# A chunked delta-rule attention and its feed-forward part: 128 steps without a loop, channel-major output, paired feed-forward groups

**Trace summary.** How to read it: one execution, slowest core, us unless ns; L and a number is a source line. 1 busy time by engine, 2 the same in 40 slices (tenths; PEclk the granted TensorE clock), 3 DMA queues, 4 the chain that set the end, 5 groups by cost and what they waited for, 6 DMA issues and landing times. The chain is left out here.

```text
span 4941.8 us, 254781 instructions
## 1 busy us (share of the span) xinstructions
PE 4206.1 (85%) x111204; PEld 3059.1 (62%) x111204; DVE 3384.7 (68%) x6633; ACT 2204.1 (45%) x5640; POOL 1340.3 (27%) x2070
## 2 busy tenths in 40 slices
PE   5888888888888888888888888888888888886887
PEld 3666666666666666666666666666666666664444
DVE  4777777777777777767777777776777777772322
ACT  3544544445545454444544445444544544542110
POOL 1232232333323223233232323323233232330000
PEclk8999999999999999999999999999999999998988
DMA  1000000000000000000000000000000000001000
GB/s 32 8 9 9 9 9 9 10 6 9 8 9 9 9 9 9 9 6 9 9 8 9 9 9 9 9 9 6 9 8 10 9 9 9 9 5 52 9 9 9
DMA packets 71214, 51.45 MB, mean 10 GB/s; under 512 B 22864, under 2 KB 69072, under 8 KB 69968
## 3 DMA queue, kind: packets, MB, share of 16 engines
q1 hardware_dynamic: 69968, 33.63, 2.5%
HBM read 31.52 MB, written 2.10 MB: 7 GB/s over the span
## 5 line engine op out<-in xcount | busy, mean ns | idle before, releaser
L874 DVE SCALAR_TENSOR_TENSOR conv<-bank,conv_h,conv 128x510 f32<-128x510 f32 (+2 forms) x1152 | 856.6, 744 | 67.5 <-ACT conv L705 22.6
L409 PE MATMUL bank<-hT,w_qkv 128*128 128x512 f32 x1536 | 762.2, 620 | 7.1 <-DVE conv L874 6.2
L941 DVE TENSOR_TENSOR kq<-kq,totals 128x512 f32<-128x512 f32 (+1 forms) x768 | 528.3, 688 | 331.8 <-PE bank L451 331.8
L1077 POOL TENSOR_TENSOR totals<-totals 128x128 f32<-128x128 f32 (+4 forms) x640 | 182.5, 285 | 1899.3 <-PE bank L451 1899.3
L451 PE MATMUL bank<-kq,ksuf 128*32 128x32 f32 x23552 | 560.5, 208 | 112.6 <-issue 107.2
L1081 POOL TENSOR_TENSOR ksuf<-ksuf,totals 128x256 f32<-128x256 f32 (+1 forms) x768 | 530.9, 691 | 111.5 <-PE bank L451 111.2
L451 PEld LDWEIGHTS bank<-kq,ksuf 128*32 128x32 f32 x23552 | 445.4, 117 | 144.1 <-issue 118.4
L730 ACT ACTIVATE Pm_high<-bank 128x256 f32<-128x256 f32 x256 | 97.6, 381 | 957.7 <-PE bank L470 957.7
L962 DVE TENSOR_TENSOR X<-bank,X 128x256 f32<-128x256 f32 x768 | 324.8, 423 | 253.2 <-PE bank L485 223.4
L485 PEld LDWEIGHTS bank<-Pm_low,X 128*32 128x32 f32 x20480 | 241.7, 112 | 404.5 <-issue 332.0
L485 PE MATMUL bank<-Pm_low,X 128*32 128x16 f32 x20480 | 302.8, 186 | 167.7 <-issue 147.5
(11 more groups left out here) (159 smaller groups left out, 8080.9 us busy)
## 6 DMA issues: line engine op xcount, KB each, us to landing
w_qkv<-in_L_attn_wk SPq DMA_DIRECT2D x32, 128.0 KB, 2.3
w_qkv<-in_L_attn_wq SPq DMA_DIRECT2D x32, 128.0 KB, 3.1
w_qkv<-in_L_attn_wv SPq DMA_DIRECT2D x32, 128.0 KB, 3.3
w_o<-in_L_attn_wo SPq DMA_DIRECT2D x32, 128.0 KB, 2.0
w<-in_L_attn_w SPq DMA_DIRECT2D x3, 1024.0 KB, 7.2
y_sb<-in_L_attn_x SPq DMA_DIRECT2D x1, 2048.0 KB, 8.6
f_b<-in_L_attn_f_b SPq DMA_DIRECT2D x32, 64.0 KB, 3.1
g_b<-in_L_attn_g_b SPq DMA_DIRECT2D x32, 64.0 KB, 1.8
```

The costliest lines, as they stand in the source:

```text
L409: mm = pe.matmul(PJ[i % 2][:, :], w_qkv[:, i, k, :], hT[:, k, pair * COLS:(pair + 1) * COLS], start=(k == 0), stop=(k == KD - 1))
L874: op = dve.scalar_tensor_tensor(out=acc[:, :, back:], in0=src[:, :, :S - back], scalar=w, in1=acc[:, :, back:], op0=ALU.mult, op1=ALU.add)
L941: op = dve.tensor_tensor(view, view, tot.unsqueeze(1).unsqueeze(3).to_broadcast([P, 2, r, m]), ALU.mult)
L1077: pool.tensor_tensor(total(q, l + 1), tot[:, :, 0], tot[:, :, 1], ALU.mult).then_inc(total_up, 1)
```

**Timings so far.**

- time, median of 3 runs: 4942.7 us (4927.0 to 4955.4)
- the profiled execution's own time: 4943.65 us
- its span: 4941.8 us
- TensorE, matmuls busy: 4206.1 us (85%)
- VectorE busy: 3384.7 us (68%)
- ScalarE busy: 2204.1 us (45%)
- GpSimd busy: 1340.3 us (27%)
- mean granted TensorE clock: 0.942
- instructions: 254,781

**Computes.**

```python
h = _rmsnorm(x, norm1_w)
q = _short_conv(h @ wq, conv_q)          # k and v likewise; 4 taps, silu
g = -jnp.exp(A_log)[:, None] * jax.nn.softplus(h @ f_a @ f_b + dt_bias)
beta = jax.nn.sigmoid(h @ b_w)
# per head, over the tokens in order:
    St = St * jnp.exp(gt)[..., None]
    err = jnp.einsum('bhk,bhkv->bhv', kt, St)
    St = St + bt[..., None, None] * kt[..., None] * (vt - err)[..., None, :]
    ot = jnp.einsum('bhk,bhkv->bhv', qt, St)
gate = (h @ g_a @ g_b).reshape(bsz, seq, H, HD)
og = o * jax.nn.sigmoid(gate)
og = og * jax.lax.rsqrt(jnp.mean(og * og, axis=-1, keepdims=True) + EPS)
x = x + (og * onorm_w).reshape(bsz, seq, P) @ wo
h2 = _rmsnorm(x, norm2_w)
y = x + jax.nn.silu(h2 @ w1) * (h2 @ w3) @ w2
x = _layernorm(x_in + y)
x = _layernorm(x + second_feed_forward(x))   # gate_w, up_w, down_w with scales
```

**Modification.** The steps are laid out without a loop, from step -1 to step 129, with constants in the waits. The output is computed with channels on partitions: the gate and output products swap their operands, ScalarE squares all of z_T in one instruction, and TensorE adds the squares up with 16 small products against ones, at the place where the transposes stood. The norm's weight is multiplied into w_o once a head, and the root is applied by VectorE when the product is added to y_sb. In the feed-forward part two groups are worked through at once, phase by phase, with two buffers each for the inputs and results; the weights of the second phase are transposed between the first down products, and each weight has its own semaphore.

```diff
@@ -280,14 +280,12 @@
...
-    gate_th = sb("gate_th", [P, CH, HD])
-    z_tok = sb("z_tok", [P, CH, HD])
-    z_sq = sb("z_sq", [P, HD])
-    z_ssq = sb("z_ssq", [P, CH])
+    gate_th = sb("gate_th", [P, COLS])
+    z_T = sb("z_T", [P, COLS])
+    z_sq = sb("z_sq", [P, COLS])
+    w_on = sb("w_on", [P, D])
     f_arg = sb("f_arg", [P, CH])
     f_norm = sb("f_norm", [P, CH])
-    o_tok = sb("o_tok", [P, CH, HD])
-    o_T = sb("o_T", [P, COLS])
 
...
@@ -514,10 +512,8 @@
                 if j == 3:
                     need(pe, g_x, capped(PAIRS * (hd + 2) - 1))
                 pe.wait_ge(conv_ready[1], capped(t + 1))
-                for n in range(CH):
-                    c = pair * COLS + n * P
-                    mm = pe.matmul(PJ[1][:, chunk(n)], gaT[:, c:c + P], g_b[:, :], start=True, stop=True)
-                mm.then_inc(gate_mm, 1)
+                pe.matmul(PJ[1][:, :], g_b[:, :], gaT[:, pair * COLS:(pair + 1) * COLS], start=True, stop=True
+                          ).then_inc(gate_mm, 1)
 
             def turn_k(t, q):
                 pe.wait_ge(ks_up, 7 * t)
@@ -561,28 +557,30 @@
                 pe.wait_ge(u1_ready, t)
                 pe.wait_ge(bt_full, t)
                 for n in range(CH):
-                    mm = pe.matmul(MB[0][:, chunk(n)], BT[:, last, chunk(n)], u_tok[:, n, :], start=True, stop=(n % 2 == 0))
+                    mm = pe.matmul(MB[0][:, chunk(n)], u_tok[:, n, :], BT[:, last, chunk(n)], start=True, stop=(n % 2 == 0))
                     if n % 2:
-                        mm = pe.matmul(MB[0][:, chunk(n)], kq[:, last, 1, chunk(n)], state[:, n // 2, :],
+                        mm = pe.matmul(MB[0][:, chunk(n)], state[:, n // 2, :], kq[:, last, 1, chunk(n)],
                                        start=False, stop=True)
                 mm.then_inc(o_mm, 1)
 
-            def turn_o(t):
-                pe.wait_ge(o_ready, t - 1)
+            def z_sums(t):
+                pe.wait_ge(ssq_ready, t - 1)
                 pe.wait_ge(k_ready, capped(t))
                 for n in range(CH):
-                    mm = pe.transpose(MB[1][:, chunk(n)], o_tok[:, n, :], ident[:, :])
-                mm.then_inc(o_turned, 1)
+                    for b, rows in enumerate(blocks):
+                        mm = pe.matmul(MB[1][rows, n * GAP:(n + 1) * GAP], block_cols(z_sq, n, b), ones[:, :],
+                                       start=True, stop=True)
+                mm.then_inc(ssq_mm, 1)
 
             def output_product(t, j, hd, i):
                 if i == 0:
                     if j == 2:
-                        pe.wait_ge(wo_in, 16 * (hd + 1))
-                    pe.wait_ge(oT_ready, t - 1)
+                        pe.wait_ge(wo_scaled, hd + 1)
+                    pe.wait_ge(f_arg_ready, t - 1)
                 else:
                     pe.wait_ge(y_added, 2 * (t - 2) + 1)
                 for n in range(2):
-                    mm = pe.matmul(MB[1][:, n * D:(n + 1) * D], o_T[:, chunk(2 * i + n)], w_o[:, :],
+                    mm = pe.matmul(MB[1][:, n * D:(n + 1) * D], z_T[:, chunk(2 * i + n)], w_on[:, :],
                                    start=True, stop=True)
                 mm.then_inc(y_mm, 1)
 
@@ -615,7 +613,7 @@
                 if front:
                     project(1, t, j, g)
                 if outp:
-                    turn_o(t)
+                    z_sums(t)
                 if middle:
                     inverse_x(1, t, q)
                     pairs_level(3, t, q, j)
@@ -751,8 +749,7 @@
                     transposed_x(5, t - 1, o)
                     act.wait_ge(gate_mm, t)
                     need(act, z_ready, t - 1)
-                    act.activation(gate_th[:, :, :], PJ[1][:, :].rearrange("p (n v) -> p n v", n=CH), ACT.Tanh,
-                                   scale=0.5).then_inc(gate_ready, 1)
+                    act.activation(gate_th[:, :], PJ[1][:, :], ACT.Tanh, scale=0.5).then_inc(gate_ready, 1)
                 if front:
                     decay_of_step(t, j, g)
                 if back:
@@ -777,8 +774,10 @@
                     tanh(0, t)
                     last_tap(1, t, j, g)
                 if outp:
-                    act.wait_ge(o_turned, t - 1)
-                    act.activation(o_T[:, :], MB[1][:, :], ACT.Copy, scale=onorm[:, :]).then_inc(oT_ready, 1)
+                    if j == 2:
+                        act.wait_ge(wo_in, 16 * (hd + 1))
+                        need(act, y_mm, 2 * (t - 2))
+                        act.activation(w_on[:, :], w_o[:, :], ACT.Copy, scale=onorm[:, :]).then_inc(wo_scaled, 1)
                 if back:
                     act.wait_ge(s1_mm, t)
                     act.activation(state[:, :, :], MB[0][:, 0:2 * P].rearrange("p (b d) -> p b d", b=2), ACT.Copy
@@ -818,11 +817,7 @@
                 if back:
                     act.wait_ge(z_ready, t)
                     need(act, f_arg_ready, t - 1)
-                    for n in range(CH):
-                        sq = act.activation(z_sq[:, :], z_tok[:, n, :], ACT.Square, accum_out=z_ssq[:, n:n + 1])
-                        if n == CH - 1:
-                            sq.then_inc(ssq_ready, 1)
-                        act.drain()
+                    act.activation(z_sq[:, :], z_T[:, :], ACT.Square).then_inc(ssq_ready, 1)
                 if ahead:
                     decay_ln(g)
 
...
@@ -964,8 +959,13 @@
             def y_add(t, j, i):
                 tile = CH * ((j - 2) % 4) + 2 * i
                 dve.wait_ge(y_mm, 2 * (t - 2) + i + 1)
-                y = y_sb[:, tile:tile + 2, :]
-                dve.tensor_tensor(y, MB[1][:, :].rearrange("p (n d) -> p n d", n=2), y, ALU.add).then_inc(y_added, 1)
+                if i == 0:
+                    dve.wait_ge(f_ready, t - 1)
+                for n in range(2):
+                    y = y_sb[:, tile + n, :]
+                    op = dve.scalar_tensor_tensor(out=y, in0=MB[1][:, n * D:(n + 1) * D],
+                                                  scalar=f_norm[:, 2 * i + n:2 * i + n + 1], in1=y, op0=ALU.mult, op1=ALU.add)
+                op.then_inc(y_added, 1)
 
             def slot(t, j, hd, front=False, middle=False, back=False, outp=False, ahead=False):
                 q, o = j % 2, (j + 1) % 2
@@ -976,25 +976,22 @@
                     decay_bias(g)
                 if middle:
                     level(0, t, q, j)
-                if outp:
-                    dve.wait_ge(ssq_ready, t - 1)
-                    dve.scalar_tensor_tensor(out=f_arg[:, :], in0=z_ssq[:, :], scalar=1.0 / HD,
-                                             in1=sq_eps[:, (j - 2) % 4, :], op0=ALU.mult, op1=ALU.add
-                                             ).then_inc(f_arg_ready, 1)
                 if front and j == 3:
                     decay_soft(g)
                 if middle:
                     level(1, t, q, j)
+                if middle:
+                    x_update(0, t, q)
+                if front:
+                    taps(0, t)
+                if middle:
+                    level(2, t, q, j)
                 if outp:
-                    dve.wait_ge(f_ready, t - 1)
-                    dve.tensor_tensor(o_tok[:, :, :], z_tok[:, :, :],
-                                      f_norm[:, :].unsqueeze(2).to_broadcast([P, CH, HD]), ALU.mult).then_inc(o_ready, 1)
-                if middle:
-                    x_update(0, t, q)
-                if front:
-                    taps(0, t)
-                if middle:
-                    level(2, t, q, j)
+                    dve.wait_ge(ssq_mm, t - 1)
+                    dve.scalar_tensor_tensor(out=f_arg[:, :],
+                                             in0=MB[1][:, 0:CH * GAP].rearrange("p (n g) -> p n g", g=GAP)[:, :, 0],
+                                             scalar=1.0 / HD, in1=sq_eps[:, (j - 2) % 4, :], op0=ALU.mult, op1=ALU.add
+                                             ).then_inc(f_arg_ready, 1)
                 if front:
                     silu(0, t, ksuf[:, o, :])
                     taps(1, t, range(1, TAPS - 1))
...
@@ -1047,8 +1044,7 @@
                     dve.wait_ge(o_mm, t)
                     dve.wait_ge(gate_ready, t)
                     need(dve, ssq_ready, t - 1)
-                    dve.scalar_tensor_tensor(out=z_tok[:, :, :], in0=gate_th[:, :, :], scalar=1.0,
-                                             in1=MB[0][:, :].rearrange("p (n v) -> p n v", n=CH), op0=ALU.add,
+                    dve.scalar_tensor_tensor(out=z_T[:, :], in0=gate_th[:, :], scalar=1.0, in1=MB[0][:, :], op0=ALU.add,
                                              op1=ALU.mult).then_inc(z_ready, 1)
                 if front:
                     scaled_v(t, o)
...
@@ -1092,12 +1088,13 @@
                 eye = ident[:, :].unsqueeze(1).to_broadcast([P, CH, P])
                 if middle:
                     level(0, t, q)
+                if middle:
+                    level(1, t, q)
+                    level(2, t, q)
```

(284 more changed lines are left out.)

175 lines of the change are left out of this document (22 added, 153 removed).

**Effect.** Faster: a run takes 7.4% less time than it did.

| | before | after |
|---|---|---|
| time, median of 4 runs | 4943.0 us (4927.0 to 4955.4) | 4580.4 us (4563.1 to 4586.2) |
| the profiled execution's own time, its span | 4943.65, 4941.8 us | 4583.57, 4581.6 us |
| matmuls busy | 4206.1 us (85%) | 4045.4 us (88%) |
| mean granted TensorE clock | 0.942 | 0.982 |
| the feed-forward part starts at | 4486 us | 4250 us |

The ratio is 0.9262 (95% interval 0.9225 to 0.9299): faster by 363 us. By the two starts of the feed-forward part, the attention part gave 236 us of it and the feed-forward part the rest: 456 us before, 332 after.

A forecast was written before the change was run, and what follows sets the result against it. The prediction took TensorE to set the end through the 128 attention steps. Its terms, 155 (loop) + 25 (output layout) + 65 (feed-forward part) = 245 us off 4943, gave about 4700 us, range 4580 to 4840.

The forecast's parts named there:

- 155 us for the loop: Attention steps: laying them out without the loop saves 5 us in each of 31 passes, 155 us in all.
- 65 us for the feed-forward part: Feed-forward part: interleaved pairs cover most of 77.6 us TensorE idle time (before turning h, turning x, first weights), saving 65 us.
- That TensorE sets the end in the attention part, and that its idle time there is code: The 128 attention steps: TensorE sets the end; its idle time is mostly "issue", with no other engine awaited.
- Without the loop, 3.5 us a pass for the stop at the jump back: Where the attention loop goes back: TensorE waits 3.5 us at each pass, which goes without the loop.
- 1.5 us a pass for the clock behind it: Matmul groups after the loop goes back: they run slower, as at a lowered clock, estimated at 1.5 us more.
- That the stops inside runs stay: Stops inside runs of matmuls look like code arriving late, also occur outside the loop, and were left in.
- 25 us for the output layout: Attention steps: fewer transposes, a VectorE product and a ScalarE copy less, sixteen small matmuls more; 0.2 us a step, 25 us.
- Slower, if straight code arrives no faster than it is used, so that it stops for 2 us three times a step: Attention steps without a loop: such stops cost 512 us against the 245, ending near 5200 us; chance of slower 0.06.

**Why the prediction was right in its direction and too small.**

The main cause of the measured 363 us: TensorE, which sets the end, stands still less, and its clock is lowered less. An attention step of 34.34 us took 32.49: the stop where the loop jumps back (0.89 us a step) is gone, and TensorE was busy for 0.99 us less a step, as its time at the lower clock level fell from 3.17 to 0.94 us. In the feed-forward part its idle time fell by 90 us and its busy time by 34. Each of two edits alone shows its share: the attention steps without their loop took the kernel before from 4933 to 4717 us (215 us), and the paired feed-forward groups alone took it to 4814 us (119 us). The rest, about 29 us, is not clear of the intervals. The 215 us belong to the old output layout: in the changed kernel a loop put back cost nothing (4542 us against 4580), as its stop at the jump came back (0.90 us a step) but other stops for code fell by 1.51 us a step.

The forecast was 4700 us with a range from 4580 to 4840; the kernel took 4580.4 us, at the range's very edge (by the ratio, 4578 us, just outside). The direction was right, and so were the stop at the jump and the covered idle time. What failed is the size of two terms: 155 us for the loop measured 215, because what follows the jump was priced at 1.5 us a pass and cost 4.2; and 65 us for the feed-forward part measured 119, because idle time was counted from three rows only and the clock was put at nothing.

- *That TensorE sets the end in the attention part, and that its idle time there is code.* Right. Of 155 stops of over 0.6 us inside runs of equal matmuls after the change, 154 lie at one place of the code modulo 256 instructions, and 148 of the 149 between 200 and 4200 us end 1.2 to 1.6 us after a packet of 16 KB of code has landed: TensorE waits there, at the border of two blocks, for the next block of its code. These are the border stops below.
- *Without the loop, 3.5 us a pass for the stop at the jump back.* Right: it was 0.89 us a step, 3.6 us a pass of four steps, and it is gone without the loop.
- *1.5 us a pass for the clock behind it.* This step failed by size. With the steps laid out and nothing else changed, 1.04 us a step, 4.2 us a pass, went beside the jump's stop: 0.69 us of busy time and 0.35 us of other waits. I had read the groups right behind the jump and left out the rest of the pass. Before the change TensorE spent 3.17 us of each step at the lower clock level, with the loop gone 1.58 us. So the term was 215 us by the medians (236 by the two traces), not 155.
- *That the stops inside runs stay.* Right: with the old layout they took 1.82 us a step with and without the loop.
- *25 us for the output layout.* Not shown. Without a loop a step took 32.43 us with the old layout and 32.49 with the new, and the attention part ended at 4248.5 and 4248.8 us. The measured ratios of the single edits leave about 29 us for it, with an interval as large.
- *65 us for the feed-forward part.* Too small; this term was 119 us with this part changed alone, 124 in the whole change. The three rows that it was counted from gave 68 us, as forecast, but all idle time of TensorE ahead of its matmuls there fell from 102 to 12 us. And I had left out the clock: the same 996 matmuls were busy for 346 us at a granted clock of 0.86 before and for 312 us at 0.98 after, where TensorE no longer stops between phases. With the feed-forward part changed alone they were busy for 312 us at 0.97, so the clock's gain is this part's own.
- *Slower, if straight code arrives no faster than it is used, so that it stops for 2 us three times a step.* It did not happen: the border stops were 1.8 us a step in all. But the mechanism is real. With the loop put back the changed kernel took 4542 us, and with a loop of two heads 4484 us, faster than without a loop: the code without a loop has its borders at ever other places of a step and stops for 1.8 us a step; the loop of one head stopped at them for only 0.29 us.

That it is the place of the blocks was shown by moving them. With 32 idle matmuls at the top of each pass of the loop of one head in the changed kernel, it took 8.6% longer, against an estimated 0.6% for the matmuls themselves (0.9 us in each of 30 passes, by the duration of such a group); border stops rose from 0.29 to 3.48 us a step, and the gain over the old layout in its loop was gone (4928 us, converted by the ratio, against 4814). With 20 idle matmuls in the kernel before, it became 2.8% faster. So the loop of the changed layout sat well, and that of the kernel before, which stopped as long as straight code (1.82 us a step), could sit better. Hence the layout was worth 272 us in a loop (4814 to 4542 us, the feed-forward part being the same) and nothing clear of the intervals without one.

Open is why the loop of one head stops so little. The stops of the straight code at the places where this loop's blocks begin add up to about 6.9 us a pass, an estimate; it showed 1.2. So the place of the blocks matters, but how long a stop at a given place is was not predicted.

How the clock is read: two stretches of the kernel before, a quiet one and one that starts at the jump back (from 2045 and from 2069 us; the number behind the GpSimd column is the granted clock):

```profile
2045.00:2065.00 20.00, 16.48 (x604) 12.98 (x604) 15.58 (x34) 8.10 (x24) 4.79 (x9) 1.00 0.05 14
2069.00:2072.30 3.30, 3.30 (x57) 3.12 (x58) 1.81 (x3) 0.77 (x2) 2.61 (x3) 0.54 0.03 10
```

TensorE stood still for 3.56 us ahead of 2068.9 us. Behind it the granted clock is 0.54, nearly all the stretch at the lower level (1.2 GHz), and TensorE is busy throughout: the loss hides in the busy time.

**What to carry to other kernels.**

Where "issue" waits fall inside runs of equal small matmuls, count instructions, not only microseconds: TensorE's code here came in blocks of 256, a block took about 3.6 us to follow, and moving the code against the blocks by a few idle matmuls changed the time by 8.6% one way and by 2.8% the other. So compare a change to the order or the form of instructions under two placements before its own work is given the credit. And when idle gaps are closed, add what the clock gives back: here it was a quarter of the feed-forward part's gain (34 of 124 us).

**What I had not expected of the hardware.**

- Laying code out straight is not the best for its arrival: in the changed kernel a loop of eight steps took 4484 us where the straight code took 4580, though it still stops at each jump (0.45 us a step). Its border stops were 0.65 us a step against 1.80.
- The blocks stand fixed to the jump: in all six kernels with a loop, of the 737 stops of over 0.6 us inside runs of equal matmuls, behind a first jump back, 729 lay 222 to 225 instructions, modulo 256, behind the first product of their pass, whatever code stood ahead of the loop.
- Idle work made a kernel faster: 20 matmuls more a pass, 2.8% less time.
